# Shared tiles split 15 and 8, late expert results added by TensorE, stores on two queues

### What is the reference?

```python
shared = silu(xt @ sw1) * (xt @ sw3) @ sw2            # every token
scores = xt @ gate_w.T
_, idx = top_k(scores + biases, 2)
topv, _ = top_k(scores, 2)
p = sigmoid(topv); p = p / sum(p, axis=-1)
h = silu(einsum('td,edh->eth', xt, w1)) * einsum('td,edh->eth', xt, w3)
y = einsum('eth,ehd->etd', h, w2)                     # 8 experts, 2 a token
comb = einsum('tk,tke->te', p, one_hot(idx, 8))
out = einsum('te,etd->td', comb, y) + shared          # and + h, the residual
```

### What does the change do?

The shared expert is done for 15 tiles ahead of the routed experts and 8 behind them. For the 8 late tiles ScalarE makes 16 diagonal matrices (the identity scaled with a token's weight) during the expert stage, in the memory of `xT`, which is free then. TensorE leaves the late tiles' shared results in two PSUM banks, four tiles a bank, and adds both expert results by a matmul with these matrices into the same banks; VectorE adds each bank to the residual in one instruction. The 15 early tiles are combined by VectorE as before: two at a time after the last three gates, then in spans of three. The order of the read-back spans follows, and even tiles are stored by SyncE, odd ones by ScalarE's queue.

```diff
-    EARLY = TILES * 12 // 23
-    SPANS = [(n * EARLY // 4, (n + 1) * EARLY // 4) for n in range(4)] + [(EARLY, EARLY + 4), (EARLY + 4, EARLY + 8), (EARLY + 8, TILES)]
+    LATE_BANKS = 2
+    PER_BANK = 4
+    EARLY = TILES - LATE_BANKS * PER_BANK
+    EARLY_SPANS = [(n * EARLY // 5, (n + 1) * EARLY // 5) for n in range(5)]
+    LATE_SPANS = [(EARLY + n * PER_BANK, EARLY + (n + 1) * PER_BANK) for n in range(LATE_BANKS)]
+    SPANS = EARLY_SPANS[:3] + LATE_SPANS[:1] + EARLY_SPANS[3:4] + LATE_SPANS[1:] + EARLY_SPANS[4:]
...
+        weigh = xT[:, :, :].rearrange("p q n -> p (q n)")[:, 0:2 * (TILES - EARLY) * P].rearrange("p (k j n) -> p k j n", j=2, n=P)
...
+        late_ps = (tok_ps, y_ps)
...
+        def store_results(eng, turn):
+
+            def store_early(k0, k1):
+                for k in range(k0, k1):
+                    if k % 2 == turn:
+                        eng.wait_ge(S.fin_ready, k + 1)
+                        store_tile(eng, k)
+
+            def store_late(n):
+                eng.wait_ge(S.late_fin, n + 1)
+                for k in range(*LATE_SPANS[n]):
+                    if k % 2 == turn:
+                        store_tile(eng, k)
+
+            store_early(0, EARLY_SPANS[3][1])
+            store_late(0)
+            store_early(*EARLY_SPANS[4])
+            store_late(1)
...
-            for k in range(TILES):
-                sp.wait_ge(S.fin_ready, k + 1)
-                store_tile(sp, k)
+            store_results(sp, 0)
             sp.wait_ge(S.out_stored, 16 * TILES)
...
-            pe.wait_ge(S.xgT_copied, NT)
-            shared(EARLY, TILES)
+            pe.wait_ge(S.hid_ready, NT)
+
+            def late_down(k):
+                pe.wait_ge(S.shid_ready, k + 1)
+                n, at = (k - EARLY) // PER_BANK, (k - EARLY) % PER_BANK * P
+                for q in range(2):
+                    ins = pe.matmul(late_ps[n][:, at:at + D], hid[:, k % 2, q, :], sw2_sb[:, q, :],
+                                    start=at == 0 and q == 0, stop=False, skip_group_check=True)
+                ins.then_inc(S.sout_done, 1)
+
+            for k in range(EARLY, TILES):
+                shared_up(k)
+                if k > EARLY:
+                    late_down(k - 1)
+            late_down(TILES - 1)
+
+            pe.wait_ge(S.weigh_ready, 2 * (TILES - EARLY))
+            for n, span in enumerate(LATE_SPANS):
+                pe.wait_ge(yin_loaded[span], 16)
+                for k in range(*span):
+                    at = (k - EARLY) % PER_BANK * P
+                    for j in range(2):
+                        ins = pe.matmul(late_ps[n][:, at:at + D], weigh[:, k - EARLY, j, :], yin[:, k, j, :],
+                                        start=False, stop=j == 1, skip_group_check=True)
+                ins.then_inc(S.mixed, 1)
...
+                if 0 <= s - WORD < 2 * (TILES - EARLY):
+                    k, j = divmod(s - WORD, 2)
+                    act.wait_ge(S.prob_ready, 1)
+                    act.activation(weigh[:, k, j, :], ident[:], ACT.Identity, scale=prob[:, EARLY + k, j:j + 1]).then_inc(S.weigh_ready, 1)
...
             for k in range(EARLY, TILES):
                 shared_silu(k)
+            store_results(act, 1)
...
             for k in range(EARLY, TILES):
                 shared_gate(k)
-                if k > EARLY:
-                    shared_add(k - 1)
-                if k >= EARLY + 6:
-                    span = SPANS[k - EARLY - 6]
-                    dve.wait_ge(yin_loaded[span], 16)
-                    combine(*span)
-            shared_add(TILES - 1)
-            for span in SPANS[TILES - EARLY - 6:]:
+                if k >= TILES - 3:
+                    lead = 2 * (k - TILES + 3)
+                    for span in EARLY_SPANS[lead // 3:(lead + 1) // 3 + 1]:
+                        dve.wait_ge(yin_loaded[span], 16)
+                    combine(lead, lead + 2)
+
+            def add_late(n):
+
+                dve.wait_ge(S.mixed, n + 1)
+                h2 = h2_all[:, LATE_SPANS[n][0]:LATE_SPANS[n][1], :]
+                dve.tensor_tensor(h2, late_ps[n][:, :].rearrange("p (k d) -> p k d", d=D), h2, ALU.add).then_inc(S.late_fin, 1)
+
+            def combine_span(span):
                 dve.wait_ge(yin_loaded[span], 16)
                 combine(*span)
+
+            combine_span(EARLY_SPANS[2])
+            combine_span(EARLY_SPANS[3])
+            add_late(0)
+            dve.wait_ge(yin_loaded[EARLY_SPANS[4]], 16)
+            combine(*EARLY_SPANS[4])
+            add_late(1)
```

More of the change, by code:

```diff
@@ L227, in audio_tower_kernel @@
                  "sup_done sact_ready shid_ready sout_done sadded up_done act_ready hid_ready w_placed out_done yo_ready "
-                 "xgT_done xgT_copied mid_ready fin_ready").split()
+                 "xgT_done xgT_copied mid_ready fin_ready weigh_ready mixed late_fin").split()
         S = type("S", (), {n: sem(n) for n in names})
```

### What does the profiler show before the change?

How to read it: one execution, slowest core, us unless ns; L and a number is a source line. 1 busy time by engine, 2 the same in 40 slices (tenths; PEclk the granted TensorE clock), 3 DMA queues, 4 the chain that set the end, 5 groups by cost and what they waited for, 6 DMA issues and landing times.

```text
span 264.5 us, 6134 instructions
## 1 busy us (share of the span) xinstructions
PE 222.9 (84%) x1809; PEld 209.8 (79%) x1809; DVE 167.8 (63%) x801; ACT 109.0 (41%) x424; POOL 102.7 (39%) x122
## 2 busy tenths in 40 slices
PE   0689999999999998668998998888998899999600
PEld 0488999999999998547997987888888898899500
DVE  1247787989889888756845644545544555536970
ACT  2123554544545456653223434544443545522100
POOL 4000015445354454557000555565666575730000
PEclk9999999999999999985999999999999999999965
DMA  3389981011010111112223322323223211019422
GB/s 87 72 197 225 276 262 42 24 41 33 32 41 23 45 33 39 35 42 72 75 52 81 94 72 68 91 62 91 69 66 83 70 59 42 23 39 344 149 86 69
DMA packets 36860, 22.52 MB, mean 85 GB/s; under 512 B 16129, under 2 KB 35211, under 8 KB 36828
## 3 DMA queue, kind: packets, MB, share of 16 engines
q1 hardware_dynamic: 33660, 16.00, 22.7%
q0 software_dynamic: 3168, 6.13, 6.9%
HBM read 13.88 MB, written 8.70 MB: 85 GB/s over the span
## 4 chain that ended last, share of the span: by engine, by line
PE 62%; issue 16%; DVE 11%; SPq 3%; ACT 3%; DMA 1%; DVEq 0%; ACTq 0%
PE tok_ps L464 8%; PE tok_ps L543 5%; DVE hid L766 5%; PE V_ps L437 4%; PE y_ps L483 4%; PE V_ps L439 4%; PE y_ps L543 4%; PE xsT_ps L498 3%; PE uT_ps L552 3%; PE V_ps L498 3%; PE V_ps L471 3%; PE n_ps L552 2%; DVE h_all L866 2%; PE y_ps L484 2%; PE xtok_ps L428 2%
## 5 line engine op out<-in xcount | busy, mean ns | idle before, releaser
L393 POOL DMA_INDIRECT results<-yo,xg x53 | 54.8, 1034 | 54.4 <-ACT yo L567 39.4
L388 POOL DMA_INDIRECT routed<-send,slot_all x46 | 44.7, 971 | 76.6 <-ACT send L601 63.6
L848 DVE COPY w_now<-w_all 128x768 f32 x53 | 30.3, 574 | 4.4 <-PE uT_ps L552 2.2
L543 PE MATMUL tok_ps<-xgT,w_now 128*128 128x128 f32 x216 | 29.3, 279 | 1.1 <-ACT xgT L567 1.0
L543 PE MATMUL y_ps<-xgT,w_now 128*128 128x128 f32 x208 | 28.1, 278 | 1.1 <-ACT xgT L567 0.7
L543 PEld LDWEIGHTS tok_ps<-xgT,w_now 128*128 128x128 f32 x216 | 26.2, 192 | 2.7 <-ACT xgT L567 2.1
L464 PE MATMUL tok_ps<-wT,xT 128*128 128x128 f32 x184 | 27.4, 295 | 0.8 <-ACT wT L567 0.8
L543 PEld LDWEIGHTS y_ps<-xgT,w_now 128*128 128x128 f32 x208 | 25.3, 192 | 2.4 <-ACT xgT L567 1.8
L567 ACT ACTIVATE XT<-V_ps 128x128 f32<-128x128 f32 x46 | 12.5, 272 | 31.9 <-PE V_ps L471 25.0
L766 DVE TENSOR_TENSOR hid<-act_h,tok_ps 128x256 f32<-128x256 f32 x27 | 11.3, 420 | 21.4 <-issue 10.6
L464 PEld LDWEIGHTS tok_ps<-wT,xT 128*128 128x128 f32 x184 | 24.0, 203 | 1.1 <-issue 1.1
(11 more groups left out here) (153 smaller groups left out, 521.0 us busy)
## 6 DMA issues: line engine op xcount, KB each, us to landing
xg<-routed SPq DMA_DIRECT2D x53, 66.0 KB
xin<-in_x_dram SPq DMA_DIRECT2D x16, 128.0 KB, 3.1
w_all<-in_L_ffn_w_dram SPq DMA_DIRECT2D x2, 1024.0 KB
xin<-results SPq DMA_DIRECT2D x5, 384.0 KB, 5.1
out_dram<-h_all SPq DMA_DIRECT2D x23, 64.0 KB
w_all<-in_L_ffn_w_dram SPq DMA_DIRECT2D x2, 512.0 KB
xin<-results SPq DMA_DIRECT2D x2, 512.0 KB, 7.5
results<-yo,xg POOLq DMA_INDIRECT x53
```

Of the source, the lines that this page charges most:

```text
L388: pool.indirect_dma_start(out=routed, out_offset=bass.IndirectOffsetOnAxis(ap=slot_all[:, k, j:j + 1], axis=0), in_=send[:, k, j, :], in_o ...
L393: pool.indirect_dma_start(out=results, out_offset=bass.IndirectOffsetOnAxis(ap=xg[:, k % XR, D:D + 1].bitcast(I32), axis=0), in_=yo[:, k % ...
L543: ins = pe.matmul(up_ps[t.index % 2][:, q * P:(q + 1) * P], w_now[:, t.index % 3, q * P:(q + 1) * P], xgT[:, t.index % 4, :], start=True, ...
L848: dve.tensor_copy(w_now[:, k % 3, :], w_all[:, bass.ds(expert(k, words), 1), :].rearrange("p a h -> p (a h)")).then_inc(S.w_placed, 1)
```

### How long did it take before?

| | |
|---|---|
| time, median of 3 runs | 267.98 us (266.74 to 270.10) |
| profiled execution, its own time | 266.25 us |
| span of the profiled execution | 264.5 us |
| TensorE matmul busy | 222.9 us (84%) |
| VectorE busy | 167.8 us (63%) |
| ScalarE busy | 109.0 us (41%) |
| mean granted TensorE clock | 0.959 |

### What did the forecast say?

It took TensorE to bound the hand-over into the experts, VectorE the order behind them, then store issue. With 4.0 us added ahead, the last store's start still moved from 259.5 to 256.7: 267.98 less 2.8 gives 265.2 us, range 262.6 to 267.8.

### Did it help?

Run time went up by 1.4%.

| | before | after |
|---|---|---|
| time, median (10 runs each) | 268.15 us | 271.99 us |
| ratio | | 1.0143, 95% interval 1.0109 to 1.0178 |
| profiled execution, its own time | 266.25 us | 274.05 us |
| span of the profiled execution | 264.5 us | 272.3 us |

The two profiled executions lie 7.8 us apart and the medians 3.84 us: the profiled one of before is 1.9 us under its median and that of after 2.1 us over. So the traces are used for what happens in each stretch, and the medians for its price. A ratio leaves out the slow runs, those more than 1.5% above the fastest of their kernel, and so is not exactly the quotient of the two medians beside it.

What follows compares the result with a forecast made beforehand.

Steps and rivals of the forecast that it cites:

- Three more shared tiles ahead of the experts: Before the experts, where TensorE bounds the hand-over: three more shared tiles at 1.34 us each start everything behind them 4.0 us later.
- The sixteen scalings on ScalarE fit into its idle time: During the expert stage: 16 scalings of the identity at 0.27 us each were expected in ScalarE's idle time.
- the strongest way to a slower kernel: ScalarE scalings delay each of their sixteen steps by the full 0.27 us: 4.3 us come back, time 269.5 us.
- VectorE needs 11.2 us from the end of tile 20's gate to its own end: Behind the experts: two gates 0.84, fifteen tiles combined 8.7, two bank additions at 0.84 each; VectorE ends at 255.9 us.
- TensorE's weighing matmuls are done near 252.6 us: Behind the experts: 32 records at 0.11 us, 3.6 us from about 249, done before VectorE wants the last.
- The store backlog shrinks from 2.9 to 0.75 us with two queues: At the end: the last store starts about 0.75 us behind VectorE, near 256.7, where one queue started it at 259.5.
- the landing takes as long as now: At the end: the last store's landing, after its start near 256.7 us, takes as long as in the kernel before.
- The sum: Whole kernel: last store's start moves from 259.5 to 256.7 us, 2.8 us less off 267.98, giving 265.2 us.

### Why was the prediction wrong?

The main cause of the outcome: the program ends when the output has been stored, and its stores ran at 86 GB/s on 4 of the 16 DMA engines, before and after the change. They moved no row until the loads of the expert results (the read-back) were nearly through, and then took 18.2 to 18.3 us for all 23 tiles. Read-back and drain together took 28.7 us from the read-back's issue before and 29.0 after, so the change's lighter work behind the experts saved nothing. Its three shared tiles ahead of the experts delayed the read-back, and with it the end, in full: moving these three tiles alone took 271.64 us against 267.76 (ratio 1.0158, 1.0116 to 1.0199), as much as the whole change lost (271.99 against 268.15, ratio 1.0143, 1.0109 to 1.0178).

Point by point:

- **Three more shared tiles ahead of the experts cost 3 x 1.34 = 4.0 us, hidden by nothing.** Right by the medians: this shift alone cost 3.9 us between them. In the trace after, the first transposition of expert rows again waits for VectorE, not for a transfer.
- **The sixteen scalings on ScalarE fit into its idle time, and the strongest way to a slower kernel is that they don't.** The first half was right. The full change with all stores on one queue took 271.20 us and the shift alone, without scalings, 271.64; and from the first expert transposition to the issue of the read-back the three kernels with scalings took 97.3, 96.2 and 94.4 us and the three without 95.6, 95.4 and 98.5. The loss did not come from there. That the figure given for it, 269.5 us, lay on the right side was luck.
- **VectorE needs 11.2 us from the end of tile 20's gate to its own end.** The term was too large, not too small: 9.8 us (247.56 to 257.31). The groups of three combining instructions start every 0.79 us, though each group's record is 0.87 long, which is 0.8 us over the fifteen tiles; and the additions out of a whole PSUM bank took 0.69 us each against an estimate of 0.84. The absolute end, forecast at 255.9, came at 257.31. (The gate that it counts from, at 240.22 in the kernel before, is the sixth of the late ones, not the fifth; it does become tile 20's.)
- **TensorE's weighing matmuls are done near 252.6 us, before VectorE wants the last of them.** They ended at 255.9 us (32 records from 251.58, two groups of 2.02 and 2.05 us), because they waited for the read-back's loads. VectorE began its last bank addition at 256.62, so nothing came of the delay.
- **The store backlog shrinks from 2.9 to 0.75 us with two queues, and the landing takes as long as now.** This is the step that failed. The prediction read the 0.65 us between stores as the queue's cost of issuing, which a second queue would halve. It was the pace of the transfers: with two queues each issued a store in 1.28 us, and the full change with one queue took 271.20 us (ratio 1.0120, 1.0079 to 1.0162), no different from two. The last store started at 263.5 us, not at 256.7: 6.2 us behind VectorE's end instead of 0.75. The landing failed too: from the last store's start to the end of the span it was 5.0 us before (259.5 to 264.5) and 8.8 after (263.5 to 272.3), since more of the drain was still to come.
- **The sum.** It took 2.8 us off: 4.0 us lost ahead of the experts, and the last store's start still brought from 259.5 to 256.7. With a last stage of fixed length behind the read-back only the 4.0 us of the first step remain: 267.98 + 4.0 = 272.0 us, and 271.99 was measured.

The sign was in the profile before the change. From 248 to 260 us its windows show 85 to 87 GB/s at a DMA share of 0.29, flat, while VectorE went from fully busy to idle. A rate that doesn't follow VectorE, which makes the tiles, points to a limit of its own. The chain of waits led from the last instruction of VectorE and so hid it.

That the limit lies in how a store is laid out over the engines was shown by the stores alone: with the same rows of 512 bytes, but each transfer laid out with 32 sequences outermost in place of 4 steps, the kernel before took 263.85 us (ratio 0.9861, 0.9797 to 0.9924) and the full change 260.06 us (0.9728, 0.9683 to 0.9772), its last stores running at 218 GB/s. A store now left 16 small closing packets where it had left 4, one for each engine. Both also group the stores of several tiles, which changes the order of the rows; the grouping by itself was not tried.

With such stores in both kernels, the change that lost 1.4% gains 1.3% (0.9728 / 0.9861 = 0.987, 263.85 and 260.06 us). The end then follows VectorE by 3.5 to 3.8 us, and from the read-back to the end it is 18.2 us with the change and 22.8 without. These 4.6 us less the 4.0 us of the shift would be a gain of 0.6 us, and 3.8 were measured. In the traces the rest lies ahead of the read-back, which the kernel with the change issues 1.0 us earlier and not 4.0 later; why is open.

What stays open: the trace after showed the experts start 5.7 us late, not 4.0. Of that, 1.4 us were there before the first early shared tile was added up (121.78 against 123.19 us), and the stretch at the 1.2 GHz level of TensorE's clock behind the tower, during which the shared tiles take longer, was 13.7 us long in it, against 10.2 before. The windows of 118 to 130 us, before and then after:

```profile
118.00:130.00 12.00, 10.72 (x62) 10.48 (x63) 8.66 (x40) 3.34 (x7) 5.70 (x6) 0.63 0.21 64
```
```profile
118.00:130.00 12.00, 10.27 (x54) 9.77 (x53) 7.80 (x37) 3.73 (x10) 5.92 (x6) 0.54 0.19 58
```

The granted clock was 0.63 and 0.54 of full speed. In the traces of the three other kernels with 15 early tiles the experts start 3.1 to 5.0 us late. Both lengths turned up with 15 early tiles (10.2 us in the full change with wide stores, 13.7 in the three other kernels), so it is no sure companion of the change; what sets it was not tried.

### What carries over to other kernels?

Before giving work to another engine in a last stage, read the rate and the share of the DMA engines there beside the engine's busy time: a flat rate far under the one seen elsewhere in the same trace (here 86 against 340 GB/s) is a sign that the stage ends with the transfers. Count the packets of a queue that carries one kind of transfer; what was left over beyond the data rows, 4 or 16 for each store here, went with the number of engines that it used. And look at the outermost dimension on both sides of a store before a second queue is tried: 32 in place of 4 took 3.9 us off the kernel before and 11.9 off the kernel after, and the second queue nothing that could be seen.

### What was not expected of the hardware?

- By its packets and its rate, one 64 KB store whose outermost dimension is 4 used 4 DMA engines: 132 packets a store, 86 GB/s. With 32 outermost it left 16 extra packets and reached 218 GB/s, with the same rows of 512 bytes.
- The time that a queue shows for issuing a store (0.647 us on one queue, 1.28 us on each of two) followed the pace of the transfers ahead of it. With wide stores it was 0.43 to 0.46 us for a transfer of 32 to 64 KB on either of the queues.
- Stores issued beside the read-back at full DMA share did not move: in the kernel after the first were issued at 248.4 us on SyncE's queue and at 249.4 on ScalarE's, and their first rows moved at 253.3 and 253.6 us, when the read-back, which ended at 254.5, was nearly through. The second queue did not bring its stores past it.
